# Finishing the last graph of the last layer by halves of its heads, beside the second half of its sums

## The diff under test

The last graph (END) gets a step of its own on VectorE and GpSimd. After six heads VectorE inverts and divides their half, and two weights later takes its elu; ScalarE takes the exponential of that half, and GpSimd gates it and adds the kept part of x, all while the other six heads are weighed and summed. The second half follows the last sum, and is gated and added by VectorE. `x + 1`, its product with the gate and the difference from x are made at the start of END's step. The layer norm statistics of END are taken by halves into buffers of their own (`end_stats`, `end_mean_var`, `end_var_eps`, `end_rstd`), epsilon is added by VectorE, and `z` and `z_exp` of END lie in the attention layer's `masked` and `probs`, the kept part in `att_flat`. END.prev() is finished with the old buffers.

The diff, without the declarations of semaphores and blank lines:

```diff
@@ -168,6 +168,10 @@
         mean_rstd = sb("mean_rstd", [P, NT])
         shift = sb("shift", [P, NT])
+        end_stats = sb("end_stats", [P, NT, 2, 6])
+        end_mean_var = sb("end_mean_var", [P, NT, 2])
+        end_var_eps = sb("end_var_eps", [P, NT])
+        end_rstd = sb("end_rstd", [P, NT])
         h_sb = sb("h_sb", [P, NT, HEADS, EV])
@@ -386,7 +390,25 @@
         attlo_ready = Signal(sem("attlo_ready"), B, (ATT,))
         out_ready = Signal(sem("out_ready"), B, (ATT,), NT)
         res_biased = Signal(sem("res_biased"), B, (ATT,))
...
+        end_z = masked[:, :, :, :].rearrange("p q t n -> p (q t n)")[:, 0:NT * C].rearrange(
+            "p (t h e) -> p t h e", t=NT, h=HEADS)
+        end_e = probs[:, :, :, :].rearrange("p q t n -> p (q t n)")[:, 0:NT * C].rearrange(
+            "p (t h e) -> p t h e", t=NT, h=HEADS)
+        kept = att_flat
+        end_y = th[:, :, :].rearrange("p t (h e) -> p t h e", h=HEADS)
+        kept_heads = kept[:, :, :].rearrange("p t (h e) -> p t h e", h=HEADS)
+        def half_of(tile, half):
+            return tile[:, :, half * HALF:(half + 1) * HALF, :]
         bias_ps_ready, bias_kept = sem("bias_ps_ready"), sem("bias_kept")
         def weights_of(name):
@@ -522,7 +544,10 @@
         def store(sp, g):
             for t in range(NT):
-                sp.wait_ge(normed.sem, normed.at(g, t + 1))
+                if g.layer == LAYERS - 1 and g.s == B - 1:
+                    sp.wait_ge(end_normed, t + 1)
+                else:
+                    sp.wait_ge(normed.sem, normed.at(g, t + 1))
                 sp.dma_start(out_dram[g.s, :, t], x[:, g.s, t]).then_inc(saved, 16)
         def graph(layer, s):
@@ -1200,6 +1225,12 @@
                     act.wait_ge(y_ready.sem, y_ready.at(g.prev()))
                     nc.scalar.activation(z_exp, z_flat, ACT.Exp, bias=minus_one[:, 0:1]).then_inc(zexp_ready.sem, 1)
+                def exp_end(half):
+                    act.wait_ge(end_z_ready, half + 1)
+                    nc.scalar.activation(half_of(end_e, half), half_of(end_z, half), ACT.Exp, bias=minus_one[:, 0:1])\
+                        .then_inc(end_exp_ready, 1)
                 def add_one(g):
                     act.wait_ge(xt_ready.sem, xt_ready.at(g))
@@ -1210,6 +1241,9 @@
                     n, b, ahead = g.next(), g.prev(), g.next().next()
                     older, project_ahead = b.prev(), exists(ahead) and is_gat(ahead)
+                    if not exists(n):
+                        gate_scale(g)
+                        nc.scalar.activation(kept[:, :, :], x[:, g.s], ACT.Copy, bias=1.0).then_inc(end_plus_ready, 1)
                     if exists(n):
                         keep_h(n)
                         keep_thT(n)
@@ -1221,11 +1255,14 @@
                         exp_z(b)
                     if exists(n):
                         exp_gd(n)
-                    gate_scale(g)
+                        gate_scale(g)
                     if exists(b) and is_att(b):
                         normalise_apply(b)
                     elif is_gat(b) and is_gat(older):
                         normalise_apply(older)
+                    if not exists(n):
+                        exp_end(0)
+                        exp_end(1)
                     if exists(ahead):
                         split_hi(ahead)
                     if exists(n):
@@ -1416,8 +1453,6 @@
                     else:
                         begin = first if layer == 0 else first_after_att if layer == ATT + 1 else gat_step
                         pipeline(act, layer, begin, gat_step, gat_to_att if layer + 1 == ATT else gat_step)
-                add_one(END)
-                exp_z(END)
                 normalise_apply(END.prev())
             @block.vector
@@ -1743,32 +1778,94 @@
                     weights(n, 0)
                     keep_vals_lo(n)
+                def invert_half(half):
+                    heads = slice(half * HALF, (half + 1) * HALF)
+                    r = rden[:, :, :].rearrange("p t (h o) -> p t h o", o=1)
+                    dve.wait_ge(half_read.sem, half_read.at(END, half + 1))
+                    nc.vector.reciprocal(r[:, :, heads, :], weighed[:, :, heads, E:EV]).then_inc(end_inverted, 1)
+                def divide_half(half):
+                    heads = slice(half * HALF, (half + 1) * HALF)
+                    r = rden[:, :, :].rearrange("p t (h o) -> p t h o", o=1)
+                    dve.wait_ge(end_inverted, half + 1)
+                    nc.vector.tensor_tensor(half_of(end_z, half), weighed[:, :, heads, 0:E],
+                                            r[:, :, heads, :].to_broadcast([P, NT, HALF, E]), ALU.mult)\
+                        .then_inc(end_z_ready, 1)
+                def elu_half(half):
+                    dve.wait_ge(end_exp_ready, half + 1)
+                    nc.vector.scalar_tensor_tensor(half_of(end_e, half), half_of(end_e, half), 1.0, half_of(end_z, half),
+                                                   op0=ALU.min, op1=ALU.max).then_inc(end_elu_ready, 1)
+                def stats_half(half):
+                    dve.wait_ge(end_y_ready[half], 1)
+                    for t in range(NT):
+                        nc.vector.bn_stats(end_stats[:, t, half, :], th[:, t, half * (C // 2):(half + 1) * (C // 2)])\
+                            .then_inc(end_stats_ready, 1)
+                def end_step(g):
+                    b, older = g.prev(), g.prev().prev()
+                    weights(g, 1)
+                    weigh_half(b, 1)
+                    weights(g, 2)
+                    invert_sums(b)
+                    weights(g, 3)
+                    gat_divide(b)
+                    normalise_rows(older)
+                    weights(g, 4)
+                    weights(g, 5)
+                    elu(b)
+                    weigh_half(g, 0)
+                    weights(g, 6)
+                    invert_half(0)
+                    weights(g, 7)
+                    divide_half(0)
+                    weights(g, 8)
+                    weights(g, 9)
+                    elu_half(0)
+                    weights(g, 10)
+                    weights(g, 11)
+                    weigh_half(g, 1)
+                    invert_half(1)
+                    divide_half(1)
+                    normalise_rows(b)
+                    elu_half(1)
+                    dve.wait_ge(end_elu_ready, 2)
+                    dve.wait_ge(gate_ready.sem, gate_ready.at(g))
+                    gate = gate4[:, g.p].rearrange("p t (h e) -> p t h e", h=HEADS)
+                    nc.vector.tensor_tensor(half_of(end_z, 1), half_of(end_e, 1), half_of(gate, 1), ALU.mult)\
+                        .then_inc(end_gated[1], 1)
+                    stats_half(0)
+                    dve.wait_ge(end_gated[1], 1)
+                    dve.wait_ge(kept_ready, 1)
+                    nc.vector.tensor_tensor(half_of(end_y, 1), half_of(end_z, 1), half_of(kept_heads, 1), ALU.add)\
+                        .then_inc(end_y_ready[1], 1)
+                    stats_half(1)
+                    dve.wait_ge(end_stats_ready, 2 * NT)
+                    nc.vector.memset(settled[:, :], 0.0)
+                    for t in range(NT):
+                        nc.vector.bn_aggr(end_mean_var[:, t, :], end_stats[:, t, :, :].rearrange("p c s -> p (c s)"))\
+                            .then_inc(end_mv_ready, 1)
+                    dve.wait_ge(end_mv_ready, NT)
+                    nc.vector.tensor_scalar(end_var_eps[:, :], end_mean_var[:, :, 1], EPS / 4, None, ALU.add)\
+                        .then_inc(end_veps_ready, 1)
                 for layer in range(LAYERS):
                     if layer == ATT:
                         pipeline(dve, layer, att_step, att_step, att_to_gat)
                     else:
                         begin = first if layer == 0 else first_after_att if layer == ATT + 1 else gat_step
-                        pipeline(dve, layer, begin, gat_step, gat_to_att if layer + 1 == ATT else gat_step)
-                weigh_half(END, 1)
-                invert_sums(END)
-                gat_divide(END)
-                normalise_rows(END.prev())
-                elu(END)
-                dve.wait_ge(elu_ready.sem, elu_ready.at(END))
-                dve.wait_ge(gate_ready.sem, gate_ready.at(END))
-                nc.vector.tensor_tensor(z_flat, z_exp, gate4[:, END.p], ALU.mult).then_inc(gated_ready.sem, 1)
-                dve.wait_ge(gated_ready.sem, gated_ready.at(END))
-                dve.wait_ge(kept_ready, 1)
-                nc.vector.tensor_tensor(th[:, :, :], z_flat, x_plus[:, :, :], ALU.add).then_inc(y_ready.sem, 1)
-                dve.wait_ge(normed.sem, normed.at(END.prev()))
-                normalise_stats(END, th)
-                settle(END)
-                normalise_moments(END)
-                dve.wait_ge(rstd_ready.sem, rstd_ready.at(END))
```

(49 more changed lines are left out.)

## What the kernel has to compute

```python
def gat(x, adj, W, b, w_src, w_dst, H_w, H_b):      # layers 0, 2, 3; 12 heads of 32
    h = einsum('bnd,ade->bane', x, W)
    th = tanh(h)
    attn = (th @ w_src) + swap(th @ w_dst)           # [b, a, n, m]
    attn = where(attn >= 0, attn, 0.2 * attn)
    attn = softmax(where(~adj, -999.0, attn))
    out = elu(merge_heads(attn @ h + b))
    gate = sigmoid(x @ H_w.T + H_b)
    return gate * out + (1.0 - gate) * x
...
x = layernorm(x + gat(x, ...))                       # last layer; eps 1e-5
```

## The kernel as it stood

| what | value |
|---|---|
| time, median of 3 (lowest to highest) | 369.37 us (368.32 to 371.09) |
| profiled execution, slowest core | span 369.6 us |
| spans of the 8 cores | 363.7 to 369.6 us |
| TensorE matmul busy | 304.4 us (82%) |
| VectorE busy | 280.7 us (76%) |
| ScalarE busy | 205.2 us (56%) |
| GpSimd busy | 191.0 us (52%) |
| last matmul of the span ends | 354.13 us |
| elu of 768 elements, VectorE (L1493) | 0.92 us |
| gate and add of 768 elements, VectorE (L1760, L1763) | 0.96 us each |
| bn_stats of 2 tiles (L261), both bn_aggr | 1.02 us, 0.3 us |
| GpSimd operation of 768 elements | 1.8 us |
| GpSimd power of 2 elements (L280) | 0.69 us |

### Profiler output for the unedited kernel

The page is one execution under the profiler, slowest core; times in us unless marked ns, Lnnn a source line. Parts: engine busy times, 40 slices in busy tenths (PEclk is TensorE's granted clock), DMA queues, the critical chain, the costliest instruction groups (busy, mean ns, idle before and its releaser), DMA issues.

```text
span 369.6 us, 8372 instructions; the slowest of 8 cores (363.7 to 369.6 us)
## 1 busy us (share of the span) xinstructions
PE 304.4 (82%) x3322; PEld 230.5 (62%) x3322; DVE 280.7 (76%) x583; ACT 205.2 (56%) x342; POOL 191.0 (52%) x189
## 2 busy tenths in 40 slices
PE   1667989897988889989995998998999989897620
PEld 1345777676766567776563666676776768685520
DVE  0744789987886688767863565799898989899894
ACT  2355586773527776866483465556555556564411
POOL 4228576787530750230304104577858494949673
PEclk9999999999998999999999799999999999998885
DMA  7934000030000000000002100000000000001102
GB/s 182 292 106 131 4 3 2 2 131 2 0 3 2 0 3 2 3 0 2 2 2 65 67 1 3 2 1 2 3 3 2 2 3 3 1 5 43 44 0 85
DMA packets 9814, 11.15 MB, mean 30 GB/s; under 512 B 3210, under 2 KB 9648, under 8 KB 9776
## 3 DMA queue, kind: packets, MB, share of 16 engines
q1 hardware_dynamic: 6256, 8.14, 7.1%
q10 hardware_dynamic: 3520, 2.49, 2.3%
HBM read 8.90 MB, written 1.57 MB: 28 GB/s over the span
## 4 chain that ended last, share of the span: by engine, by line
PE 45%; DVE 16%; ACT 6%; issue 6%; POOL 2%; DMA 1%; SPq 0%; POOLq 0%; ACTq 0%; DVEq 0%
PE ps_h L659 5%; PE ps_b L674 5%; PE ps_o L701 5%; PE ps_h L785 5%; PE ps_t L253 4%; DVE buf_a L1455 3%; PE ps_t L635 3%; PE ps_o L691 3%; PE ps_h L245 3%; PE ps_b L845 2%; PE ps_h L247 2%; PE ps_h L246 2%; DVE x_lo L1428 2%; DVE stats L261 2%; ACT x_hi L1122 1%
## 5 line engine op out<-in xcount | busy, mean ns | idle before, releaser
L1455 DVE SCALAR_TENSOR_TENSOR buf_a<-ps_b,maskT 128x512 f16<-128x512 f32 x144 | 94.7, 679 | 20.0 <-PE ps_b L674 14.6
L674 PE MATMUL ps_b<-s_parts,pick 128*128 128x256 f16 x288 | 56.1, 280 | 13.4 <-DVE buf_a L1455 7.5
L701 PE MATMUL ps_o<-buf_b,buf_a 128*128 128x66 f16 x1152 | 57.1, 195 | 2.8 <-DVE buf_a L1455 2.7
L701 PEld LDWEIGHTS ps_o<-buf_b,buf_a 128*128 128x128 f16 x1152 | 52.2, 99 | 8.7 <-DVE buf_a L1455 3.4
L674 PEld LDWEIGHTS ps_b<-s_parts,pick 128*128 128x128 f16 x288 | 24.6, 99 | 25.4 <-issue 16.0
L245 PE MATMUL ps_h<-w_hi,x_hi 128*128 128x384 f16 x96 | 32.6, 339 | 3.5 <-DVE x_lo L1428 2.9
L246 PE MATMUL ps_h<-w_lo,x_hi 128*128 128x384 f16 x96 | 32.3, 336 | 0.0
L247 PE MATMUL ps_h<-w_hi,x_lo 128*128 128x384 f16 x96 | 32.1, 335 | 0.0
L1840 POOL TENSOR_TENSOR buf_b<-buf_g,buf_b 128x792 f16<-128x792 f32 x12 | 25.4, 2119 | 11.0 <-ACT buf_b L1181 11.0
L459 POOL TENSOR_TENSOR w_lo<-w_stage,w_hi 128x1152 f16<-128x1152 f32 x8 | 19.7, 2473 | 20.4 <-ACT w_stage L451 20.4
L1127 ACT ACTIVATE th<-ps_h 128x768 f32<-128x768 f32 x12 | 9.7, 811 | 31.4 <-PE ps_h L247 31.4
(11 more groups left out here) (143 smaller groups left out, 812.3 us busy)
## 6 DMA issues: line engine op xcount, KB each, us to landing
w_stage<-in_L_gnn_W SPq DMA_DIRECT2D x3, 576.0 KB, 4.8
w_stage<-in_L_gnn_H_w SPq DMA_DIRECT2D x3, 576.0 KB, 5.6
out_x<-x SPq DMA_DIRECT2D x8, 192.0 KB, 1.9
x<-in_x SPq DMA_DIRECT2D x2, 384.0 KB, 5.6
x<-in_x ACTq DMA_DIRECT2D x2, 384.0 KB, 7.0
gate_bias<-in_gate_b SPq DMA_DIRECT2D x1, 576.0 KB
w_stage<-in_L_gnn_Wq SPq DMA_DIRECT2D x1, 576.0 KB, 10.2
w_stage<-in_L_gnn_Wk SPq DMA_DIRECT2D x1, 576.0 KB, 11.7
```

The lines of the kernel that those rows point to most:

```text
L674: last = nc.tensor.matmul(ps_b[:, h % 2, m * N:(m + 1) * N], pick[:, g.p, h, m * P:(m + 1) * P], s_parts[:, g.p, :], start=True, stop=True)
L701: last = nc.tensor.matmul(sums[:, t, h % HALF].rearrange("p r e -> p (r e)"), w_att[:, h % NW, m, t * P:(t + 1) * P], vals[g.p][:, r, m, h ...
L1455: nc.vector.scalar_tensor_tensor(w_att[:, h % NW], ps_b[:, h % 2, :].rearrange("p (m n) -> p m n", m=NT), 0.0, maskT[:, g.s], op0=ALU.is_l ...
```

## Forecast, written ahead of the run

VectorE was taken to set the pace at the end of the last layer: 4.7 us saved in its chain, last sums some 2.3 us later, 2.4 us net from 369.4, giving 367.0 us, range 364.8 to 369.4.

## Measured

Change in run time: -0.47%.

| | before | after |
|---|---|---|
| time, median | 369.36 us | 367.94 us |
| ratio of the times | | 0.9953, 95% interval 0.9934 to 0.9973 |
| span of the profiled slowest core | 369.6 us | 365.3 us |

The change makes the kernel faster by 0.47%, about 1.7 us of 369.36, with an interval of 1.0 to 2.4 us. Both medians are over 16 runs and lie 1.4 us apart; the ratio leaves out one run of each kernel, of 397.84 and 392.21 us, which ran in a slower state.

The account below looks back on a forecast made before the run.

Parts of the forecast that it names:

- The tail: From the last matmul to the final scaling, VectorE's serial chain was to shrink from 12.1 us to 7.4 us, saving 4.7.
- The moved GpSimd operations: Two 1.8 us operations, fitting only partly in GpSimd's 2.75 us gap, were to delay the previous graph's divide about 1.2 us.
- The half divide and half elu: Ahead of the last sums, the previous graph's three later 1.8 us GpSimd operations were to cost these another 1 to 1.5 us.
- The first half's 1.25 us of VectorE work: Reciprocal, divide and elu before the last sums; VectorE's idle 0.87 and 0.51 us were to take most of it.
- the sum forecast: Whole change: 4.7 us saved at the end, last sums some 2.3 us later, 2.4 us net gain.
- The slower case: SBUF-only VectorE operations each wait for a full GpSimd operation, 5 times 1.2 us on average: 6.0 lost, 4.7 won, 370.7 us.

## Looking back

### Why the prediction was right, and which term was mis-sized

**The main cause.** The kernel got 1.7 us faster (ratio 0.9953, interval 0.9934 to 0.9973) because the chain behind the last sums shrank by 4.5 us, of which 2.9 us were given back ahead of them. Of these 2.9 us, 2.4 went away when GpSimd's operations there were cut to 2 of 384 columns: nearly all of them are the time in which VectorE operations with both inputs in SBUF stood behind GpSimd's. What is left equals what one small part of the change brings: with separate buffers for the last graph's statistics alone the kernel took 0.9958 of the time before (0.9936 to 0.9979). Finishing the first half of the heads early brought nothing that the runs can tell apart: with the buffers and the early kept part, but all in full width after the last head, it was 0.9956 (0.9932 to 0.9981).

The stretches, in us, as means of the eight cores of one profiled execution each; the lead runs from the last graph's first neighbour sums (the matmuls with which TensorE opens the sums of its first half) to the weighing of its second half, the tail from there to the final scaling. In the two last kernels outputs stay unfinished:

| kernel | lead | tail | sum |
|---|---|---|---|
| before | 11.61 | 11.95 | 23.55 |
| own statistics buffers alone | 11.21 | 10.31 | 21.51 |
| and the kept part made early, full width | 13.35 | 8.96 | 22.31 |
| the change | 14.49 | 7.42 | 21.91 |
| the change, GpSimd's work for the previous graph cut to 2 of 384 columns | 13.53 | 7.24 | 20.77 |
| and the kept part's as well | 12.12 | 7.24 | 19.36 |

- **The tail was forecast at 7.4 us; it took 7.24 on the slowest core.** Right, each group of terms within 0.2 us. (The mean of the cores, 7.42, holds four on which the half divide behind the last sums still took 0.77 to 0.97 us instead of 0.56; that it meets the forecast is chance.) The wait of 1.70 us for the previous graph's layer norm went (buffers alone: tail 11.95 to 10.31). The divide came back from 2.43 to about 0.95 us once GpSimd's subtraction lay elsewhere (early kept part: tail 10.31 to 8.96). Half widths, with epsilon added by VectorE and not by GpSimd, took another 8.96 - 7.42 = 1.54 us.
- **The moved GpSimd operations were to cost 1.2 us ahead.** Right. On the slowest core the previous graph's divide took 2.18 us instead of 0.94, and over the eight cores the time from the first to the second neighbour sums grew from 6.51 to 7.69 us. It was 7.68 with the kept part made early and all in full width, and came back to 6.48 once the kept part was narrowed too.
- **The half divide and half elu were to lose another 1 to 1.5 us behind GpSimd.** Right. They took 2.17 and 0.99 us on the slowest core and nearly the same on three others, 1.28 and 0.96 on the other four, against 0.55 each without GpSimd beside them: a loss of 2.1 and of 1.1 us. With the previous graph's GpSimd operations narrowed the lead fell by 0.96 us, less than the rows lost, since VectorE then waits for TensorE between the weights.
- **The first half's 1.25 us of VectorE work was to vanish for the most part in two idle times of VectorE, 0.87 and 0.51 us, and stood in the sum at nothing.** This term was mis-sized: it cost 0.5 us. With nearly all of GpSimd's large operations gone, so that nothing on VectorE was stretched by more than 0.14 us, the lead was still 0.51 us above the one before. The idle 0.51 us took none of the work: it lies behind the last weights, where VectorE waits for the last head's sums, and it is still 0.51 us on all eight cores of that kernel. The 0.87 us stood only on the cores whose second neighbour sums ran at TensorE's lower clock (1.37 to 1.54 us, six cores before, with 0.69 to 0.87 us idle). There the time from the second neighbour sums to the weighing rose from 5.3 or 5.4 us (5.9 on one core) to 5.6 or 5.7; where they ran at the higher clock (0.89 us) there was no such idle, and it rose from 4.14 us (two cores) to 5.06 us (one core). The sum forecast was 2.4 us of gain, measured was 1.7; this half microsecond is most of the difference.
- **The slower case** (every operation waits a whole 1.8 us, 370.7 us) did not come about. On the slowest core three operations lost 1.24, 1.61 and 0.46 us, 3.3 in all and not 6.0: behind the last sums the half divide took 0.56 us there and at most 0.97 on the others, and the half elu 0.53.
- **TensorE's clock, which the forecast left out, cost the change little.** From the second neighbour sums to the weighing the granted clock of the slowest core was 0.50 in the change (347.39 to 354.73 us; that is the level of 1.2 GHz) and 0.71 before. But in the change VectorE set the pace there: ahead of the second weighing it waited 0.71 us for TensorE, before the change 0.51, so 0.2 us is what the chain shows of the clock. Where VectorE had less to do the clock weighed more. With the kept part made early and all in full width this stretch took 5.68 us as a mean instead of 5.10, though no VectorE operation in it got longer; the granted clock was 0.54 on its core 0, whose span is its longest. So that kernel doesn't price the halves by themselves, and a kernel with the halves but without the early kept part was not run.

### What to carry to other kernels

Before splitting a chain to overlap it, price each moved instruction beside what the other engines do at that place: here an elementwise VectorE operation with both inputs in SBUF took up to 1.6 us more than its own 0.56 us beside a GpSimd operation of 1.8 us. Count idle time as room only where the new work can be done in it: a wait behind the last item holds none, and a wait that comes from a low clock is not there on every core. Look first for waits that only exist since two items share a small buffer; here buffers of 20 numbers per partition earned as much as the whole reordering, within what the runs can tell. When a chain is shortened behind a point, measure the stretch ahead of that point as well, from a common event, before you credit the gain.

### What the runs showed of the hardware

The collision has two outcomes from one program. On half of the cores the previous graph's divide came first and took 1.07 us; GpSimd's multiplication then took 2.53 instead of 1.82 us, and its next operation blocked VectorE at the elu, 2.10 us instead of 0.95. Core 2 of the change:

```profile
339.81 1.07 DVE L1522 TENSOR_TENSOR buf_d<-buf_e,rden 128x768 f32<-128x768 f32 x1
340.02 2.53 POOL L2016 TENSOR_TENSOR att_flat<-att_flat,buf_c 128x768 f32<-128x768 f32 x1
...
342.63 1.85 POOL L2018 TENSOR_TENSOR att_flat<-x,att_flat 128x768 f32<-128x768 f32 x1
343.19 2.10 DVE L1528 SCALAR_TENSOR_TENSOR buf_d<-buf_d 128x768 f32<-128x768 f32 x1
```

The second neighbour sums begin 7.6 to 7.8 us after the first either way (6.5 to 6.6 before). Up to there the loss keeps its size while it changes the instruction: a normal duration in one row does not show that a collision was avoided. Behind them the two orders differ: the half divide took 1.27 or 1.28 us on these four cores and 2.17 or 2.18 on the others, and the lead was 14.0 to 14.2 us against 14.9 to 15.0. It is also a case of what the Trainium skill, SBUF — State Buffer, section "Who interferes with whom", says, that the order of issue decides which of the two blocks; the trace agrees with 2.18 us for VectorE in one order and 2.53 us for GpSimd in the other.

TensorE's clock did matter where TensorE set the pace. In the kernel before, the eight matmuls of the second neighbour sums took 1.37 to 1.54 us on six cores and 0.89 on two. The lead of these two was 10.6 and 10.7 us; of the six, five had 11.8 or 11.9 and one 12.5. With the last graph's own statistics buffers as the only change, four cores had the short lead. So 1.2 us of difference between cores in this stretch is not the change's. The cores with the short second sums had the low clock earlier: their first neighbour sums took 1.00 to 1.52 us in these two kernels, 0.87 on the others. Core 5 of the kernel before:

```profile
339.42 1.15 PE L691 MATMUL ps_o<-buf_b,neg_adj 128*128 128x198 f16 x8 [0.50 <-DVE buf_e L1473]
...
345.88 0.89 PE L691 MATMUL ps_o<-buf_b,neg_adj 128*128 128x198 f16 x8 [1.31 <-DVE buf_e L1473]
```
